# The softmax exponential moved behind the transpose, one score product for each head on a quarter of the array, and the rounds loop written out

## The diff under test

Each head's scores become a product of their own (49 x 49 useful, on 64 rows and 49 columns of the array), so that a head's rows start at partition 0 or 64, and each score bank is zeroed once for the rows between. The shifted scores are transposed ahead of the exponential, and ScalarE's exponential reads the transpose from PSUM and writes the transposed probabilities, in four pieces. VectorE's copy of them is gone, and the normalisation of the input goes from ScalarE to VectorE. TensorE makes two of the four transposes ahead of the q, k and v products of the next group and two after them. The 14 middle rounds of the last stage become a Python loop, so that their instructions stand in the program one after the other.

```diff
+            TN = 64 + WT
+
+            def t_view(r):
+
+                at = T[r][PROW, 0:W4 * TN]
+                return bass.AP(at.tensor, at.offset, [at.ap[0], [TN, W4], [64, 2], [1, WT]])
...
-                def exps(u, t):
-                    act.wait_ge(sub.sem, sub.done(u, t))
-                    live = p[0:2 * WT, t, :, :, :, 0:WT].rearrange("p r w s t -> p (r w s) t")
-                    nc.scalar.activation(live, live, ACT.Exp, scale=SCALE).then_inc(exs.sem, 1)
+                def exps(u, e, t):
+                    b, r = divmod(t, 2)
+                    act.wait_ge(tps.sem, tps.done(u, t))
+                    if t == 0:
+                        act.wait_ge(ops.sem, ops.done(u - 2))
+                    nc.scalar.activation(pt[PROW, e, r, :, b, :, :].rearrange("p h w t -> p w h t"),
+                                         t_view(r),
+                                         ACT.Exp, scale=SCALE).then_inc(exs.sem, 1)
 
                 def invert(u):
 
@@ -479,22 +480,21 @@
                     act.wait_ge(lns.sem, lns.done(u))
                     nc.scalar.activation(rec[:, :], rec[:, :], ACT.Exp, scale=-1.0).then_inc(recs.sem, 1)
 
-                def group(u, e, before=True, more=True, far=True):
-                    exps(u, 0)
+                def group(u, e, before=True, more=True):
                     if before:
                         invert(u - 1)
-                    exps(u, 1)
+                    exps(u, e, 0)
+                    exps(u, e, 1)
                     if more:
                         evac_q(u + 1, 1 - e)
                         evac_k(u + 1, 1 - e)
+                    exps(u, e, 2)
+                    exps(u, e, 3)
+                    if more:
                         evac_v(u + 1, 1 - e)
-                    if far:
-                        normalise(u + 2, e)
...
                     for n in range(W4):
                         for r in range(2):
                             own = slice(64 * r, 64 * r + 64)
-                            ins = nc.tensor.matmul(psum[0:2 * WT, 2 * b + r, n * 2 * WT:(n + 1) * 2 * WT],
-                                                   q[own, e, b, n, :, :].rearrange("p h t -> p (h t)"),
-                                                   k[own, e, b, n, :, :].rearrange("p s t -> p (s t)"),
-                                                   start=True, stop=True)
+                            for h2 in range(2):
+                                ins = nc.tensor.matmul(psum[64 * h2:64 * h2 + WT, 2 * b + r,
+                                                            n * 2 * WT:(n + 1) * 2 * WT],
+                                                       q[own, e, b, n, h2, :],
+                                                       k[own, e, b, n, :, :].rearrange("p s t -> p (s t)"),
+                                                       start=True, stop=True)
                     ins.then_inc(sps.sem, 1)
 
                 def transposes(u, t):
                     b, r = divmod(t, 2)
-                    pe.wait_ge(exs.sem, exs.done(u, b))
-                    pe.wait_ge(ptsb.sem, ptsb.done(u, t - 2))
+                    pe.wait_ge(sub.sem, sub.done(u, b))
+                    pe.wait_ge(exs.sem, exs.done(u, t - 2))
                     for n in range(W4):
-                        ins = nc.tensor.transpose(T[r][PROW, n * 2 * WT:(n + 1) * 2 * WT],
-                                                  p[0:2 * WT, b, r, n, :, :].rearrange("p s t -> p (s t)")[:, PROW],
-                                                  c("ident")[0:2 * WT, 0:2 * WT])
+                        ins = nc.tensor.transpose(T[r][:, n * TN:(n + 1) * TN],
+                                                  p[PROW, b, r, n, :, :].rearrange("p s t -> p (s t)"),
+                                                  c("ident")[PROW, PROW])
                     ins.then_inc(tps.sem, 1)
 
...
+                    transposes(u, 0)
+                    transposes(u, 1)
                     if more:
                         project_qk(u + 1, 1 - e)
                         project_v(u + 1, 1 - e)
-                    for t in range(4):
-                        transposes(u, t)
+                    transposes(u, 2)
+                    transposes(u, 3)
                     if before:
                         project_out(u - 1)
 
+                pe.wait_ge(s_zero, 4)
...
                 def softmax_shift(u, b):
-                    src = psum[0:2 * WT, 2 * b:2 * b + 2, 0:4 * W4 * WT // 2].rearrange("p r (a k) -> p r a k", k=WT)
-                    top = mx[0:2 * WT, b, :, :]
+                    src = psum[PROW, 2 * b:2 * b + 2, 0:4 * W4 * WT // 2].rearrange("p r (a k) -> p r a k", k=WT)
+                    top = mx[PROW, b, :, :]
                     dve.wait_ge(sps.sem, sps.done(u, b))
                     nc.vector.tensor_reduce(top, src, AX.X, ALU.max).then_inc(mxs.sem, 1)
                     dve.wait_ge(mxs.sem, mxs.done(u, b))
                     dve.wait_ge(tps.sem, tps.done(u - 1, 2 * b + 1))
-                    nc.vector.tensor_tensor(p[0:2 * WT, b, :, :, :, 0:WT].rearrange("p r w s t -> p r (w s) t"), src,
-                                            top.unsqueeze(3).to_broadcast([2 * WT, 2, 2 * W4, WT]),
+                    nc.vector.tensor_tensor(p[PROW, b, :, :, :, 0:WT].rearrange("p r w s t -> p r (w s) t"), src,
+                                            top.unsqueeze(3).to_broadcast([64 + WT, 2, 2 * W4, WT]),
                                             ALU.subtract).then_inc(sub.sem, 1)
 
-                def evac_probs(u, e, t):
-                    b, r = divmod(t, 2)
-                    dve.wait_ge(tps.sem, tps.done(u, t))
-                    if t == 0:
-                        dve.wait_ge(ops.sem, ops.done(u - 2))
-                    nc.vector.tensor_copy(pt[PROW, e, r, :, b, :, :].rearrange("p h w t -> p w h t"),
-                                          T[r][PROW, 0:2 * W4 * WT].rearrange("p (w h t) -> p w h t", w=W4, h=2))\
-                        .then_inc(ptsb.sem, 1)
+                def normalise(u, e):
+                    dve.wait_ge(raw_in[e], 16 * (u - e) + 32)
+                    dve.wait_ge(vps.sem, vps.done(u - 2))
+                    nc.vector.tensor_scalar(
+                        xg[:, e, :].rearrange("p (ww wi wj) -> p ww wi wj", ww=GW, wi=WS),
+                        raw[:, e, :].rearrange("p (wi wj ww) -> p ww wi wj", wi=WS, ww=GW),
+                        bn_scale[0][:, :], bn_bias[0][:, :], ALU.mult, ALU.add).then_inc(xg_s.sem, 1)
...
-                def group(u, e, before=True, twice=True):
+                def group(u, e, before=True, twice=True, far=True):
                     softmax_shift(u, 0)
                     softmax_shift(u, 1)
                     if before:
                         normalise_out(u - 1)
                     if twice:
                         stats(u - 2, e)
-                    for t in range(4):
-                        evac_probs(u, e, t)
+                    if far:
+                        normalise(u + 2, e)
                     if before:
                         bias_out(u - 1, 1 - e)
 
+                for n in range(4):
+                    nc.vector.memset(bank[n][:, :], 0.0).then_inc(s_zero, 1)
                 dve.wait_ge(s_init2, 5)
+                normalise(0, 0)
+                normalise(1, 1)
...
                 body(0, None, None)
                 body(1, 0, None)
-                with eng.Fori(1, PAIRS - 1) as i:
+                for i in range(1, PAIRS - 1):
                     body(i + 1, i, i - 1)
                 body(None, PAIRS - 1, PAIRS - 2)
                 body(None, None, PAIRS - 1)
```

More of the change, by code:

```diff
@@ L217, in build @@
         s_init2 = sem("attention_buffers_zeroed")
+        s_zero = sem("score_banks_zeroed")
         xg_s = step("xn_ready", 1, 2)
@@ L226, in build @@
         sub = step("scores_shifted", 2, 2)
-        exs = step("probs_ready", 2, 2)
-        tps = step("probs_transposed", 4, 2)
-        ptsb = step("probsT_ready", 4, 2)
+        tps = step("shifted_transposed", 4, 2)
+        exs = step("probsT_ready", 4, 2)
         ops = step("attn_out_product", 1, 2)
@@ L382, in build @@
             v = sb("v", [128, 2, GW, 2, 2, 32], at=part)
-            p = sb("probs", [128, 2, 2, W4, 2, 64], at=part)
+            p = sb("shifted", [128, 2, 2, W4, 2, 64], at=part)
             mx = sb("max", [128, 2, 2, 2 * W4], at=part)
@@ L390, in build @@
             st2 = sb("x_mid_stats", [128, GROUPS, 6], at=part)
-            SA, SB = (0, 1), (2, 3)
             DEN, O, T = bank[4], bank[5], bank[6:8]
             PROW = slice(0, 64 + WT)
+            TN = 64 + WT
+            def t_view(r):
+                at = T[r][PROW, 0:W4 * TN]
+                return bass.AP(at.tensor, at.offset, [at.ap[0], [TN, W4], [64, 2], [1, WT]])
             block = part.enter_context(nc.Block())
@@ L436, in _ @@
             def _(act):
[L437 to L443, removed]
```

(35 more changed lines are left out.)

## The computation

```python
xn = _bn(x, gamma1, beta1)
qkv = _conv1x1(xn, qkv_w, qkv_b)
q, k, v = (_windows(t) for t in jnp.split(qkv, 3, axis=1))
scale = 1.0 / jnp.sqrt(jnp.asarray(C, x.dtype))
attn = jax.nn.softmax(jnp.einsum('bhnqd,bhnkd->bhnqk', q, k) * scale, axis=-1)
o = jnp.einsum('bhnqk,bhnkd->bhnqd', attn, v)
o = _conv1x1(_unwindows(o), proj_w, proj_b)
x = shortcut + o
```

## Baseline

| | whole span, busy us | 300 to 1100 us (attention), busy us |
|---|---|---|
| TensorE products | 3005.8 (86%) | 742.5 of 800 |
| VectorE | 2335.3 (67%) | 721.5 |
| ScalarE | 2341.3 (67%) | 639.8 |
| GpSimd | 790.6 (23%) | 199.5 |
| granted TensorE clock | 0.975 | 1.00 |

### One profiled run, no edit

The page is one execution under the profiler, slowest core; times in us unless marked ns, Lnnn a source line. Parts: engine busy times, 40 slices in busy tenths (PEclk is TensorE's granted clock), DMA queues, the critical chain, the costliest instruction groups (busy, mean ns, idle before and its releaser), DMA issues.

```text
span 3499.3 us, 124535 instructions
## 1 busy us (share of the span) xinstructions
PE 3005.8 (86%) x48232; PEld 2183.9 (62%) x48232; DVE 2335.3 (67%) x4434; ACT 2341.3 (67%) x4433; POOL 790.6 (23%) x837
## 2 busy tenths in 40 slices
PE   0089999999999978998998998998988989989987
PEld 0067777777777736765766756656656657566574
DVE  3479999999899934557457466465474574664666
ACT  0077787887877845667577577576576675775764
POOL 3012222222222230222212212212222222122123
PEclk9999999999999988999999999999999999999997
DMA  6722222222222210010010010010000100100000
GB/s 119 120 53 56 52 57 56 53 57 55 53 57 55 52 31 14 4 29 18 14 29 14 18 29 9 23 29 4 28 24 8 29 16 16 29 13 19 19 6 25
DMA packets 146022, 121.96 MB, mean 35 GB/s; under 512 B 106016, under 2 KB 139808, under 8 KB 144032
## 3 DMA queue, kind: packets, MB, share of 16 engines
q1 hardware_dynamic: 137504, 98.03, 12.8%
q0 software_dynamic: 8192, 19.28, 1.7%
HBM read 78.70 MB, written 38.54 MB: 34 GB/s over the span
## 4 chain that ended last, share of the span: by engine, by line
PE 35%; ACT 13%; issue 8%; DVE 5%; POOL 2%; ACTq 1%; DVEq 0%; DMA 0%; POOLq 0%; SPq 0%
PE bank L1007 35%; ACT var_rstd L866 2%; ACT gate_t L881 2%; POOL two_periods L828 2%; ACT gate_u L890 2%; ACT ffn_y L908 1%; DVE gated L1237 1%; ACT squares L858 1%; DVE tokens_front L1252 1%; ACT mixer_out L900 1%; DVE gate_t L1227 1%; ACT mlp_hidden L852 1%; ACT mlp_in L846 1%; ACT var_rstd L869 1%; DVE ffn_hidden L1263 1%
## 5 line engine op out<-in xcount | busy, mean ns | idle before, releaser
L472 ACT ACTIVATE probs<-probs 98x784 f32<-98x784 f32 x256 | 223.5, 873 | 201.9 <-DVE probs L627 200.5
L1007 PEld LDWEIGHTS bank<-constants,dft 113*96 113x96 f32 x2112 | 229.3, 177 | 167.5 <-issue 120.7
L805 POOL TENSOR_TENSOR out_chunk<-tokens_tail,ffn_o 128x448 f32<-128x448 f32 x112 | 116.8, 1043 | 885.7 <-DVE ffn_o L1268 885.7
L556 PE MATMUL bank<-constants,probs 98*113 98x98 f32 x2048 | 274.8, 277 | 36.8 <-DVE probsT L636 36.2
L1007 PE MATMUL bank<-constants,dft 113*96 113x98 f32 x2112 | 238.8, 263 | 73.9 <-issue 58.1
L1321 DVE COPY dft<-bank 128x462 f32<-128x462 f32 x128 | 82.0, 641 | 317.4 <-PE bank L1007 317.4
L881 ACT ACTIVATE gate_t<-bank,weights 96x245 f32<-96x245 f32 (+1 forms) x448 | 218.1, 540 | 113.2 <-PE bank L1007 112.9
L426 POOL TENSOR_TENSOR x_mid_group<-proj_out,x_residual 128x392 f32<-128x392 f32 x128 | 129.8, 1014 | 705.6 <-DVE proj_out L649 704.0
L636 DVE COPY probsT<-bank 113x392 f32<-113x392 f32 x512 | 263.8, 557 | 35.8 <-PE bank L556 35.8
L624 DVE TENSOR_REDUCE max<-bank 98x16 f32<-98x784 f32 x256 | 248.4, 970 | 46.5 <-PE bank L545 46.5
L556 PEld LDWEIGHTS bank<-constants,probs 98*113 98x113 f32 x2048 | 232.1, 178 | 65.3 <-DVE probsT L636 55.2
(11 more groups left out here) (127 smaller groups left out, 6876.4 us busy)
## 6 DMA issues: line engine op xcount, KB each, us to landing
x_stats_in<-x_dram SPq DMA_DIRECT2D x32, 588.0 KB, 10.5
x_group<-x_dram SPq DMA_DIRECT2D x256, 73.5 KB, 2.5
x_residual<-x_dram SPq DMA_DIRECT2D x256, 73.5 KB, 1.9
x_mid<-x_mid_group POOLq DMA_DIRECT2D x256, 73.5 KB, 2.1
xmid_chunk<-x_mid SPq DMA_DIRECT2D x224, 84.0 KB, 2.0
out_dram<-out_chunk SPq DMA_DIRECT2D x224, 84.0 KB, 1.9
weights<-weights_dram SPq DMA_DIRECT2D x1, 1121.0 KB, 5.1
constants<-constants_dram SPq DMA_DIRECT2D x1, 471.0 KB, 6.2
```

The lines of the kernel that those rows point to most:

```text
L472: nc.scalar.activation(live, live, ACT.Exp, scale=SCALE).then_inc(exs.sem, 1)
L556: ins = nc.tensor.transpose(T[r][PROW, n * 2 * WT:(n + 1) * 2 * WT], p[0:2 * WT, b, r, n, :, :].rearrange("p s t -> p (s t)")[:, PROW], c( ...
L805: nc.gpsimd.tensor_tensor(ob[:, k % 2, :], xb[:, tok], o16[:, k % 2, :], ALU.add)\
L1007: return nc.tensor.matmul(dst, lhs, rhs, start=start, stop=stop)
```

## Forecast, written ahead of the run

The prediction took a ring through TensorE and ScalarE to bound the attention stage, and TensorE's stands at round turns to cost time in the last stage: 3499.9 - 26 - 50 + 2 = 3426 us, range 3388 to 3462.

## Measured

The kernel now needs 4.8% less time.

The changed kernel takes 3333.64 us, the median of 4 runs (3331.73 to 3340.86), beside 3501.45 us for the kernel before on the same chip. The ratio is 0.9521, with a 95% interval of 0.9502 to 0.9541: 168 us less, where 74 us less were forecast.

The account below looks back on a forecast made before the run.

Parts of the forecast that it names:

- a ring through both TensorE and ScalarE: Attention stage: attention products, two transposes, q and k projection, then ScalarE's copies and exponentials set the pace, 7.95 us a group.
- The ring at 7.95 us: Attention stage: a group falls from 8.16 to 7.95 us, 0.2 us in each of 128 groups, 26 us in all.
- ScalarE's part: Attention stage: copies of q and k, two exponentials and copy of v, four pairs at about 1.06 us, 4.2 us.
- the danger that each would cost the 0.87 us of the larger one: Attention stage: exponentials stay at 0.87 us, a group takes 8.6 us, adding 60 us; chance of a slower kernel 0.06.
- TensorE's part: Attention stage: attention products 1.57 us, two transposes about 1.1 us, q and k projection 0.90 us.
- The hand-overs: Attention stage: handing over between TensorE and ScalarE takes 0.15 us a group.
- Slightly wider transposes as a small cost: Attention stage, TensorE: the transposes become slightly wider; no separate size given.
- Narrower score products as a gain of a few tenths at most: Attention stage, TensorE: twice as many, half as wide score products gain at most a few tenths of their 1.80 us.
- The rounds written out, 50 us: Last stage: written-out code runs through the 13 turns, taking about 3.9 us off each, 50 us.
- Zeroing the score banks, 2 us: Zeroing the score banks adds about 2 us to the kernel.

## Review

### Why the kernel gained more than was forecast

The forecast was 3426 us, in a range from 3388 to 3462 us, and 3333.6 us were measured. The attention stage gained 125 us where 26 were forecast, and the last stage 33 us where 50 were forecast.

**The main cause of the measured outcome.** A group of windows fell from 8.18 to 7.20 us, 125 us over the attention stage. TensorE's idle time there is gone: 54 us less in 750 us (696.1 busy before, 750.0 after), which is 0.59 of the 0.98 us; the other 0.39 us are shorter pieces, 0.22 us of them the transposes. The gain takes two things of the change together: TensorE does two of the four transposes ahead of the next group's q, k and v products, so that ScalarE's exponentials run under those; and the exponential lies behind the transpose, so that the first transposes need only the shifted scores. With that order undone alone the changed kernel took 3436.5 us, and its group 8.04 us. With that order alone put into the kernel before, it took 3500.0 us, and its group 8.19 us: the first transpose then waited about 0.75 us for its exponential. What the normalisation's move from ScalarE to VectorE added was not tested by itself. It took 1.1 us a group off ScalarE, and ScalarE has about 0.05 us to spare between its copies; but it also stands still for 1.2 us a group elsewhere, where the normalisation might have fitted.

**That VectorE and TensorE would not set the pace, but a ring through both TensorE and ScalarE would.** The ring is attention products, two sets of transposes, q and k product, then ScalarE's copies and exponentials, then the next attention products. That ScalarE's instructions limit the group was seen rightly: with a further copy of 0.47 us on ScalarE a group grew by 0.42 us, although ScalarE was idle for about a quarter of the time. But in the changed kernel TensorE's own work sets the pace, if only by a little. With 113 instead of 128 columns of weights all four sets of transposes took longer, 0.10 us together, and the group grew by those 0.10 us, though only two of the sets lie in the ring. And where ScalarE comes last, it is with the copy of k ahead of the scores (0.39 us of idle time there, with the further copy), and not with the copy of v ahead of the attention products.

**The ring at 7.95 us: this is the step that failed.** It measured 7.24 us in one group, 7.20 us in the mean. (The terms of the forecast as written add up to 7.92 us; the difference does not matter here.) ScalarE's part had been put at 4.2 us, four pairs of instructions at the 1.06 us that the pair for k lasted. It takes 3.62 us. The duration of a pair is no pace: the next pair begins before the last has ended, after 0.96 and 0.94 us for q and k, and the two exponentials take only 0.75 us. The profile before showed it already, as the pair for k began at 613.77 us and that for v at 614.71 us. One exponential lasts 510 ns, so the danger that each would cost the 0.87 us of the larger one, which would have made the ring 8.6 us, did not come. TensorE's part had been put at 3.57 us and takes 3.27 us: the attention products 1.52 instead of 1.57 us, the transposes 0.92 instead of 1.1 us, the q and k product 0.83 instead of 0.90 us (here too a duration had stood for the distance to the next start). The hand-overs were 0.13 and 0.22 us, against 0.15 us. So a saving of 0.21 us a group was forecast and 0.98 us measured, 26 us against 125. Had all terms of the ring been sized rightly, TensorE's own sum of pieces, 7.24 us in the same group with the stand inside the scores, would still have had to be set beside it, and the forecast did not make that sum.

**Slightly wider transposes as a small cost.** They became shorter, not longer: eight took 0.92 instead of 1.03 us. Each has 113 instead of 98 columns on the streamed side, but its stationary side went from 113 to 128 columns, and that is a part of it. With 113 columns put back alone, eight took 0.97 us, a weight load rose from 141 to 178 ns in the mean, a group by 0.10 us, and the kernel to 3343.6 us. The Trainium skill, in "TensorE: Matmul & The Clock Gate", section "Weight-path perf modes — Fast Weight Load (FWL) and DoubleRow", has the fast weight load on when the number of weights is 128 and the type is not FP32. The transposes here are FP32 and still 128 columns load faster than 113; the measurement decides, and whether it is the same mechanism no run here shows. Nor do the runs show what the rest of the shorter pace comes from.

**Narrower score products as a gain of a few tenths at most.** They gained next to nothing in the changed kernel: 1.71 us against 1.73 us a group. By themselves they are a little shorter: in the run with the further copy on ScalarE they took 1.59 us, against 1.65 us for one product for each pair of heads, in two kernels that differ in more than this. But in the changed kernel their second half waits for VectorE's copy of the output projection, and the weight loads stand still for 0.16 us there. They cost something elsewhere, since they are why the transposes have 113 streamed columns instead of 98. With one product for each pair of heads put back the kernel took 3309.7 us, and 7.07 us a group. It is the one part of the change that made the kernel slower, by 16 us (groups) to 24 us (medians).

**The rounds written out, 50 us.** They gave 33 us: with the loop put back alone the kernel took 3366.9 us, and a round 133.24 instead of 130.97 us. The stand at the turn did go, from 4.25 to 0.64 us, but VectorE's seven updates of `tokens_tail`, 8.7 us long, had been running on under it. Without the stand TensorE waits up to 2.6 us at a time for what comes behind them, and 34 of the 50 us came back in these waits. The term was the stand of the one engine, and what the next late engine takes back was left out. That alone would have given some 16 us. The rest of the 33 us was not forecast at all: TensorE's products in the 15 rounds took 1797.7 instead of 1816.3 us, and the granted clock over the span was 0.977 to 0.979 instead of 0.972 to 0.974, which is worth some 17 us by estimate (half a per cent of 3340 us). That the 33 us come as near to 50 us as they do is in part luck. That a turn costs is in line with the Trainium skill, "Runtime: NRT & Kernel Launch", section "Instruction fetch mechanics": a taken branch to outside the fetched window forces a fetch before execution can go on. The trace agrees in that only the turn stood still for so long, and the written-out code for at most 0.64 us; what the 4.25 us consist of no run here shows.

**Zeroing the score banks, 2 us.** It takes 2.11 us of VectorE and costs the kernel nothing, since VectorE then stands still for 8.23 us before its first normalisation, while the first input tile is on its way.

### What to carry to other kernels

In a software pipeline, take the time of a piece from the start of one row to the start of the next, and not from the length of a merged row: on ScalarE four pairs of instructions took 3.62 us from the first start to the last end, where four times the length of one pair had given 4.2 us, and that was the largest part of this forecast's error. Then set the ring beside the busiest engine's own sum, as the longer of the two is the pace. Where an engine's work lies between two pieces of the busiest engine, look for an operation that can change places with another (here the exponential and the transpose), so that the order can be changed; neither the move nor the order alone was worth anything near what both gave together. Before adding up what a removed stall gives, ask which other engine was catching up under it, and look at the granted clock behind it.

### What the runs showed of the hardware that was not expected

- An FP32 weight load of 128 columns took 141 ns in the mean and one of 113 columns 178 ns, with nothing else changed in the kernel; eight transposes paced at 0.92 and 0.97 us. With 98 rows and 98 columns streamed, 128 columns of weights also took 141 ns.
- Sixteen score products of 64 rows by 98 columns of weights (32 records) took 1.73 us, and thirty-two of 64 by 49 columns (64 records) 1.71 us with a stand of 0.16 us inside. In the runs where neither was held up they took 1.65 and 1.59 us: half the weights in each, on a quarter of the array, saved 0.06 us between two kernels that differ in more than this.
- A stand of 0.16 us ahead of a row's second half shows only in the weight loads (PEld), while the row of products reads as busy throughout.
- The three kernels with the rounds in a loop ran at a granted clock of 0.971 to 0.975 over the span, the five with the rounds written out at 0.976 to 0.981. Behind a stand of 4.25 us at the turn the clock was 0.50 for about 4 us, and ten `dft` products took 1.94 instead of 1.06 us.
- The same strided normalisation of 128 x 392 elements took 1106 ns on ScalarE and 632 ns on VectorE.
